# Gate-bias operations and weight sums later in their engines' orders, and an activation at the head of ScalarE's program

### What is the reference?

```python
h = layernorm(x)
q, k, v = rope(h @ wq), rope(h @ wk), h @ wv      # 16 query heads, 4 key heads, head size 8
x = x + softmax(causal(q @ k.T / sqrt(8))) @ v @ wo
h = layernorm(x)
w = top4_softmax(h @ router_w + router_b)         # of 16 experts
gate, up = h @ gate_up[e] + bias                  # even and odd columns
gate, up = min(gate, 7), clip(up, -7, 7)
x = x + sum_e w[e] * (((up + 1) * gate * sigmoid(1.702 * gate)) @ down[e] + down_b[e])
```

### Which lines change?

Three things move. The gate-bias operations `bl` go from behind `Kh.0` to behind `M.0.5` in VectorE's order. The four sums `ws` go from between the pairs to between the exponentials `E` in ScalarE's, and with them `flip` and `spread` (TensorE) and `wm`, `wtop`, `wsc` (VectorE), and by some places `hi` and the first `lo`. ScalarE's program begins with an exponential of one column of the zeroed tile `still`, into a new tile that nothing reads.

```diff
--- before.py
+++ after.py
@@ -60,10 +60,10 @@
 TILES = (3, 2, 1, 0)
 TENSOR_ORDER = """
 xt.B xt.A idle.0.2 q.B k r.B q.A r.A v idle.0.7 K.0 pr.B.0 pr.B.1 idle.0.3 K.1 M.0.0 M.0.1 idle.0.6 pr.B.2 M.0.2 M.0.3 pr.B.3
-M.0.4 pr.B.4 M.0.5 pr.B.5 pr.B.6 pr.B.7 M.0.6 M.0.7 M.1.0 flip pr.A.0 pr.A.1 spread pr.A.2 pr.A.3 pr.A.4 M.1.1 pr.A.5 T.0 M.1.2
+M.0.4 pr.B.4 M.0.5 pr.B.5 pr.B.6 pr.B.7 M.0.6 M.0.7 M.1.0 pr.A.0 pr.A.1 pr.A.2 pr.A.3 pr.A.4 M.1.1 pr.A.5 T.0 M.1.2
 M.1.3 pr.A.6 pr.A.7 M.1.4 idle.0.2 M.1.5 S.0.3.0 M.1.6 S.0.3.1 M.1.7 S.0.0.0 M.2.0 S.0.0.1 S.0.1.0 M.2.1 S.0.1.1 M.2.2 S.0.2.0
-M.2.3 T.1 M.2.4 S.0.2.1 M.2.5 idle.0.2 S.1.3.0 S.1.3.1 M.2.6 S.1.0.0 M.2.7 idle.0.1 M.3.0 S.1.0.1 S.1.1.0 M.3.1 S.1.1.1 M.3.2
-M.3.3 T.2 S.1.2.0 M.3.4 S.1.2.1 M.3.5 V.0.0 S.2.2.0 S.2.2.1 S.2.0.0 M.3.6 M.3.7 M.4.0 V.0.1 M.4.1 M.4.2 S.2.0.1 M.4.3 T.3 M.5.0
+M.2.3 T.1 M.2.4 S.0.2.1 M.2.5 idle.0.2 S.1.3.0 S.1.3.1 M.2.6 S.1.0.0 M.2.7 idle.0.1 M.3.0 flip S.1.0.1 S.1.1.0 M.3.1 S.1.1.1 M.3.2
+spread M.3.3 T.2 S.1.2.0 M.3.4 S.1.2.1 M.3.5 V.0.0 S.2.2.0 S.2.2.1 S.2.0.0 M.3.6 M.3.7 M.4.0 V.0.1 M.4.1 M.4.2 S.2.0.1 M.4.3 T.3 M.5.0
 S.2.1.0 S.2.1.1 M.5.1 V.0.2 M.5.2 M.5.3 T.4 S.3.2.0 M.6.0 M.6.1 S.3.2.1 S.3.0.0 S.3.0.1 V.0.3 T.5 S.3.1.0 S.3.1.1 S.4.1.0 M.7.0
 M.7.1 S.4.1.1 T.6 S.4.0.0 S.4.0.1 V.1.0 oT.0 S.5.1.0 S.5.1.1 S.5.0.0 V.1.1 onT.0 V.1.2 y.0 S.5.0.1 S.6.0.0 S.6.0.1 oT.1 V.2.0 T.7
 onT.1 V.2.1 y.1 x2.0 S.7.0.0 S.7.0.1 idle.3.2 oT.2 idle.3.7 onT.2 x2.1 idle.3.3 y.2 V.3.0 lg.0 oT.3 idle.4.5 x2.2 idle.4.2 onT.3
@@ -73,10 +73,10 @@
 """.split()
 
 SCALAR_ORDER = """
-xc.B xc.A k0 q0.B k1 vv q1.B q0.A Kl.0 pr.B.0 pr.B.1 q1.A ws.0 Kl.1 ws.1 pr.B.2 ws.2 pr.B.3 pr.B.4 ws.3 pr.B.5 pr.B.6 pr.B.7
-pr.A.0 pr.A.1 pr.A.2 pr.A.3 pr.A.4 pr.A.5 mT.0 pr.A.6 pr.A.7 E.0.3.0 E.0.3.1 E.0.0.0 E.0.0.1 E.0.1.0 E.0.1.1 E.0.2.0 mT.1 E.0.2.1
-E.1.3.0 E.1.3.1 E.1.0.0 hi.0 E.1.0.1 E.1.1.0 mT.2 E.1.1.1 E.1.2.0 E.1.2.1 hi.1 E.2.2.0 E.2.2.1 E.2.0.0 hi.2 E.2.0.1 hi.3 mT.3
-E.2.1.0 E.2.1.1 mT.4 E.3.2.0 E.3.2.1 E.3.0.0 E.3.0.1 oc.0 mT.5 E.3.1.0 E.3.1.1 E.4.1.0 E.4.1.1 mT.6 E.4.0.0 E.4.0.1 E.5.1.0
+xc.B xc.A k0 q0.B k1 vv q1.B q0.A Kl.0 pr.B.0 pr.B.1 q1.A Kl.1 pr.B.2 pr.B.3 pr.B.4 pr.B.5 pr.B.6 pr.B.7
+pr.A.0 pr.A.1 pr.A.2 pr.A.3 pr.A.4 pr.A.5 mT.0 pr.A.6 pr.A.7 E.0.3.0 E.0.3.1 E.0.0.0 E.0.0.1 ws.0 E.0.1.0 E.0.1.1 ws.1 E.0.2.0 mT.1 E.0.2.1 ws.2
+E.1.3.0 E.1.3.1 ws.3 E.1.0.0 E.1.0.1 E.1.1.0 mT.2 E.1.1.1 E.1.2.0 E.1.2.1 hi.0 E.2.2.0 E.2.2.1 E.2.0.0 hi.1 E.2.0.1 hi.2 mT.3
+E.2.1.0 hi.3 E.2.1.1 mT.4 E.3.2.0 E.3.2.1 E.3.0.0 E.3.0.1 oc.0 mT.5 E.3.1.0 E.3.1.1 E.4.1.0 E.4.1.1 mT.6 E.4.0.0 E.4.0.1 E.5.1.0
 E.5.1.1 E.5.0.0 onT.0 oc.1 E.5.0.1 E.6.0.0 E.6.0.1 mT.7 onT.1 oc.2 x2.0 E.7.0.0 E.7.0.1 onT.2 x2.1 oc.3 lexp.0 x2.2 onT.3 RU.0.0
 RG.0.0 RU.1.0 RG.1.0 lexp.1 x2.3 lexp.2 rT.0 RU.0.1 RG.0.1 lexp.3 RU.1.1 GL.0 RG.1.1 RU.2 GL.1 rT.1 RG.2 RU.3 GL.2 RG.3 RU.4 rT.2
 rT.3 GL.3 RG.4 RU.5 GL.4 RG.5 RU.6 GL.5 RG.6 GL.6 RU.7 RU.8 RG.7 GL.7 RG.8 RU.9 GL.8 RG.9 RU.10 GL.9 RG.10 RU.11 GL.10 RG.11 RU.12
@@ -84,10 +84,10 @@
 """.split()
 
 VECTOR_ORDER = """
-st.B st.A av.B av.A xn.B xn.A qc.B kc qs.B ka qa.B qc.A kl qs.A ql.B k2 qa.A q2.B ql.A Kh.0 bl q2.A Kh.1 M.0.0 M.0.1 M.0.2 M.0.3
-M.0.4 M.0.5 wm M.0.6 wtop M.0.7 wsc cut.0 M.1.0 M.1.1 mH.0 M.1.2 M.1.3 M.1.4 M.1.5 M.1.6 M.1.7 M.2.0 cut.1 M.2.1 M.2.2 mH.1 M.2.3
-M.2.4 M.2.5 M.2.6 M.2.7 M.3.0 cut.2 M.3.1 M.3.2 mH.2 M.3.3 M.3.4 M.3.5 lo.0 lo.1 M.3.6 M.3.7 M.4.0 cut.3 M.4.1 M.4.2 mH.3 M.4.3
-M.5.0 cut.4 M.5.1 M.5.2 mH.4 M.5.3 M.6.0 cut.5 M.6.1 lo.2 cut.6 mH.5 lo.3 lo.4 mH.6 lo.5 lo.6 on.0 M.7.0 M.7.1 lo.7 cut.7 x1.0
+st.B st.A av.B av.A xn.B xn.A qc.B kc qs.B ka qa.B qc.A kl qs.A ql.B k2 qa.A q2.B ql.A Kh.0 q2.A Kh.1 M.0.0 M.0.1 M.0.2 M.0.3
+M.0.4 M.0.5 bl M.0.6 M.0.7 cut.0 M.1.0 M.1.1 mH.0 M.1.2 M.1.3 M.1.4 M.1.5 M.1.6 M.1.7 M.2.0 cut.1 M.2.1 M.2.2 mH.1 M.2.3
+M.2.4 M.2.5 M.2.6 M.2.7 M.3.0 wm cut.2 wtop M.3.1 M.3.2 wsc mH.2 M.3.3 M.3.4 M.3.5 M.3.6 M.3.7 M.4.0 cut.3 M.4.1 M.4.2 mH.3 M.4.3
+M.5.0 cut.4 M.5.1 lo.0 M.5.2 mH.4 lo.1 M.5.3 M.6.0 cut.5 M.6.1 lo.2 cut.6 mH.5 lo.3 lo.4 mH.6 lo.5 lo.6 on.0 M.7.0 M.7.1 lo.7 cut.7 x1.0
 on.1 x2n.0 mH.7 x1.1 on.2 x2n.1 x1.2 x2n.2 lg.0 on.3 cs.0 rt.0 x1.3 x2n.3 lg.1 lg.2 cs.1 x2l.3 cs.2 lg.3 rt.1 cs.3 rt.2 rt.3 AC.0
 AC.1 bi.0 bi.1 AC.2 AC.3 bi.2 bi.3 AD.0 AC.4 AD.1 AC.5 AD.2 AC.6 AD.3 AD.4 AD.5 AC.7 AD.6 AC.8 AD.7 AC.9 AD.8 AC.10 AD.9 AC.11
 AD.10 AC.12 AD.11 AC.13 AD.12 AC.14 AD.13 AC.15 AD.14 AD.15
@@ -199,7 +199,7 @@
         ones_rows = con[:, 1280:1281]
         selq_s, selk_s = sb("selq_s", [P, NKK * NG, 3, P], U16), sb("selk_s", [P, 2, 3, P], U16)
         sel_q, sel_k = selq_s[:].bitcast(BF16), selk_s[:].bitcast(BF16)
-        still = sb("still", [P, S], BF16)
+        still, table_in = sb("still", [P, S], BF16), sb("table_in", [P, 1])
         wo_s, rw_s, rb_s = sb("wo_s", [P, D]), sb("rw_s", [P, E]), sb("rb_s", [P, E])
         gu_s, dn_s, dnb_s = sb("gu_s", [P, E, 2, FF]), sb("dn_s", [P, E, D]), sb("dnb_s", [E, D])
         gub_s = sb("gub_s", [P, E, 2])
@@ -623,6 +623,9 @@
         def _(act):
             a = nc.scalar
 
+            act.wait_ge(still_rdy, 1)
+            a.activation(table_in[:], still[:, 0:1], ACT.Exp)
+
             def tokens(h):
                 act.wait_ge(done[f"xt.{h}"], 1)
                 a.activation(xT[:, HALVES[h]], bank_xt[h][:, HALVES[h]], ACT.Copy).then_inc(done[f"xc.{h}"], 1)
```

### What did one profiled run look like?

The page is one execution under the profiler, slowest core; times in us unless marked ns, Lnnn a source line. Parts: engine busy times, 40 slices in busy tenths (PEclk is TensorE's granted clock), DMA queues, the critical chain, the costliest instruction groups (busy, mean ns, idle before and its releaser), DMA issues.

```text
span 130.7 us, 3103 instructions; the slowest of 8 cores (127.9 to 130.7 us)
## 1 busy us (share of the span) xinstructions
PE 111.5 (85%) x748; PEld 62.5 (48%) x748; DVE 93.9 (72%) x272; ACT 87.0 (67%) x165; POOL 41.3 (32%) x50
## 2 busy tenths in 40 slices
PE   5747965799999999998999778669999999999860
PEld 1223843366433424434333445444467867676650
DVE  0351682859999999999987637577328997878882
ACT  0023278675599998788877532759799879999900
POOL 6440000000030303020334621108485494767600
PEclk9975799869999999999999999975799999999999
DMA  2899986000000000000000000000000000000002
GB/s 65 135 257 309 338 263 264 10 3 0 5 0 0 5 0 0 3 0 5 0 0 3 5 0 0 5 0 0 5 0 0 3 3 5 0 0 0 0 5 80
DMA packets 2608, 5.79 MB, mean 44 GB/s; under 512 B 656, under 2 KB 2080, under 8 KB 2336
## 3 DMA queue, kind: packets, MB, share of 16 engines
q1 hardware_dynamic: 2592, 5.60, 14.8%
HBM read 5.33 MB, written 0.26 MB: 43 GB/s over the span
## 4 chain that ended last, share of the span: by engine, by line
PE 51%; DVE 17%; issue 11%; DMA 11%; SPq 5%; DVEq 1%; POOL 1%; POOLq 0%
PE ps_s L559 16%; DMA gub_s<-gate_up_b 11%; PE ps_s L440 5%; PE ps_m L611 5%; DVE negmax L863 5%; PE ps_s L487 3%; PE ps_o L501 3%; PE ps_x L611 3%; PE ps_m L460 3%; PE ps_o L611 2%; PE ps_m L458 2%; PE ps_s L460 1%; DVE acc L957 1%; DVE gu_lo L855 1%; DVE Qs L870 1%
## 5 line engine op out<-in xcount | busy, mean ns | idle before, releaser
L361 POOL TENSOR_SCALAR low<-low 128x512 f32<-128x512 f32 x16 | 23.8, 1485 | 16.1 <-ACT low L731 15.9
L346 POOL TENSOR_SCALAR_AFFINE_SELECT probs<-probs 128x1024 f32<-128x1024 f32 x8 | 8.8, 1104 | 51.9 <-ACT probs L689 51.9
L689 ACT ACTIVATE probs<-ps_s 128x512 f32<-128x512 f32 x40 | 21.4, 599 | 2.8 <-PE ps_s L487 2.4
L559 PE MATMUL ps_s<-x2hl,gu_hi 128*128 128x512 f16 (+2 forms) x72 | 21.6, 390 | 0.6 <-DVE x2hl L832 0.6
L863 DVE TENSOR_REDUCE negmax<-ps_m 128x1 f32<-128x512 f32 (+3 forms) x30 | 18.4, 636 | 1.5 <-PE ps_m L460 1.2
L731 ACT ACTIVATE low<-ps_s,up_b,w_neg 128x512 f32<-128x512 f32 (+2 forms) x18 | 13.0, 722 | 3.6 <-PE ps_s L559 3.6
L559 PE MATMUL ps_s<-x2hl,gu_lo 128*128 128x512 f16 (+2 forms) x36 | 13.9, 387 | 0.0
L721 ACT ACTIVATE glu<-ps_s,gate_b,w_neg 128x512 f32<-128x512 f32 (+2 forms) x18 | 13.0, 722 | 0.9
L945 DVE SCALAR_TENSOR_TENSOR acts<-low,glu 128x512 f32<-128x512 f32 x16 | 10.9, 683 | 2.6 <-ACT glu L736 2.5
L487 PE MATMUL ps_s<-Qs,Ks 128*128 128x512 bf16 x40 | 12.6, 380 | 0.0
L736 ACT ACTIVATE glu<-glu,limit 128x512 f32<-128x512 f32 x16 | 11.4, 715 | 0.5
(11 more groups left out here) (170 smaller groups left out, 196.2 us busy)
## 6 DMA issues: line engine op xcount, KB each, us to landing
gu_s<-gate_up SPq DMA_DIRECT2D x1, 2048.0 KB, 16.3
dn_s<-down SPq DMA_DIRECT2D x1, 1024.0 KB, 15.7
selq_s<-sel_q SPq DMA_DIRECT2D x1, 768.0 KB, 10.3
con<-consts SPq DMA_DIRECT2D x1, 640.5 KB, 7.9
X<-x SPq DMA_DIRECT2D x2, 128.0 KB, 3.4
out<-y_out SPq DMA_DIRECT2D x4, 64.0 KB, 1.6
selk_s<-sel_k SPq DMA_DIRECT2D x1, 192.0 KB, 8.0
w_s<-w_qkv SPq DMA_DIRECT2D x1, 176.0 KB, 4.3
```

The lines of the kernel that those rows point to most:

```text
L361: g.tensor_scalar(low[:, e % RING], low[:, e % RING], 2 * LIMIT, None, ALU.min).then_inc(clip_done, 1)
L559: last = mm(bank[:, at], w[:, e, which, :], x2hl[:, xp, at], start=(k == 0), stop=(k == 2))
L689: a.activation(probs[:, slot(t, j), kk, half, :], ps_s[:, s % SCORE_BANKS, :], ACT.Exp).then_inc(exp_done, 1)
```

### How fast was the old version?

| what | us |
|---|---|
| median of 3 runs | 131.14 (131.03 to 131.23) |
| profiled execution, span of its slowest core | 130.7 |
| spans of the 8 cores in it | 127.9 to 130.7 |
| TensorE busy | 111.5 |
| VectorE busy | 93.9 |
| ScalarE busy | 87.0 |
| GpSimd busy | 41.3 |

### What did the forecast say?

VectorE's maxima were taken to bound the kernel from 36 to 63 us. Earlier pairs 3.3 us, plus 1.0 for shorter pairs, less 1.0 for the sums, gave 3.3 us saved: 127.8 us, range 126.2 to 129.4.

### Faster or slower?

Run time went up by 2.4%.

The changed kernel took 133.68 us (median; 133.39 to 135.3) against 131.21 us (131.03 to 131.79) for the kernel before: ratio 1.0238, interval 1.0167 to 1.0309. It is slower by about 2.5 us; the profiled execution took 133.39 us, and its slowest core's span is 131.9 us. Medians and ranges take in all executions; ratios and intervals leave out those that a lower clock on some cores made longer, among them the profiled one of the changed kernel, so its cores 5 to 7, which kept the full clock from 30 to 60 us, are given apart where that matters.

The account below looks back on a forecast made before the run.

Parts of the forecast that it names:

- the early gain: Ahead of the attention stage: the query-key pairs resume some 3.3 us earlier, and perhaps 1 us more comes from shorter pairs.
- The table load's 1.28 us: Head of ScalarE's program: loading the table while input is on its way brings all up to the keys about 1.2 us earlier.
- VectorE's 2.32 us wait for the gate biases' input: VectorE before the high keys: moving the gate-bias operation back removes this wait and saves about 2.1 us.
- shorter pairs 1 us more: Query-key pairs: the four sums leave them and the TensorE gap before the low clock shrinks, perhaps 1 us more.
- the price of the sums, 1.0 us: Attention stage on ScalarE: four sums, 4.2 us, meet 3.2 us of idle time, so 1.0 us has no room.
- The strongest way to the other side: Attention stage: scores turn ScalarE-bound, all 4.2 us of sums push them, early gain lost; about 132.5 us, chance of slower 0.06.

### Why was the prediction wrong?

**The outcome and its main cause.** The kernel was forecast at 127.8 us, faster by 3.3, and took 133.68 us against 131.21, slower by 2.5 us. The main cause is that the sums of the expert weights, and with them all that hangs on their result, now stand in the attention stage, where VectorE, TensorE and ScalarE were all nearly full. With the sums back among the query pairs and the chain behind them at its old places, but the gate biases still late and the activation still at the head, the kernel took 128.49 us, 0.978 of the kernel before.

**Right: the early gain.** The table load's 1.28 us and VectorE's 2.32 us wait for the gate biases' input were forecast to bring the pairs 3.3 us forward, and shorter pairs 1 us more. The last high keys came 4.5 us earlier (21.51 to 16.97 us, median of the cores; 3.5 to 4.5 us over all five kernels that have both moves), and the pairs took 0.4 us less (10.13 to 9.76). One thing was missed here: the table load's 1.2 us, summed as a gain of its own, was worth nothing alone. With the activation at the head as the only change the keys' product was ready at about 17.3 us, but the high keys still waited for the gate biases' input until 21.3 us, and the time was 131.69 us against 131.41, no gain. That trace shows a second wait that ends at nearly the same time: ScalarE waited for the weights' transfer until 19.42 us in front of the first sum, and so ended the second key copy behind it at 21.15 us only. The change took that sum out of the way as well. What the gate-bias move is worth without the other two was not run.

The Trainium skill, "ScalarE: Activation LUTs", section "What ACT_TABLE_LOAD costs", gives about 1,283 ns for a table load and about 1,380 ns of drain beside it for every switch to a different set. The traces agree on the load, 1.28 us, and show no drain behind it, so the measured 1.28 us is the price here: the next activation starts 1.29 us after the load's start before the change (9.13 to 10.42 us) and 1.30 us after it (1.54 to 2.84 us).

**Wrong: the price of the sums, 1.0 us.** This is the term that failed: where 1.0 us was forecast, the runs showed 6.9. It took four sums at 1.05 us, 4.2 us, and subtracted 3.2 us of ScalarE's idle time from 36 to 63 us. The stage between the first and the eighth turned maxima grew by 6.9 us, from 36.98 to 43.92 (medians; 43.2 on the cores with the full clock). Three things were left out:

- The idle time was counted over 27 us, but the sums were put into 8 us of it, between exponentials from 33 to 41 us. The comparable windows before, 36 to 42 and 42 to 48 us (that kernel runs about 5 us later), had ScalarE busy 5.53 and 5.72 of 6.00 us: 0.75 us of room, not 3.2. The scaled weight that stood there at 42.75 us and moved behind made room for 1.14 us more, which is still far from 4.2. With sums of 64 columns in place of 1,024 the four activations shrank by 3.2 us (4 times 1.05 to 0.26 us), and the stage by 3.2 us, to 40.75 us. Part of that is TensorE's clock: on the slowest core it was granted at 0.72 from 42 to 48 us, after 2.53 us of work in the 6 us ahead. Three cores kept the full clock from 30 to 60 us, one of them after 2.37 us of work, and still took 43.19 to 43.22 us for the stage, 2.4 us above the 40.75, and the others 43.51 to 44.37 us; so the clock is 1.2 us at most and not the main cause.
- The sums were priced as ScalarE's time alone, but a chain through three engines hangs on them: addition, transpose, maximum, broadcast, scale. Each engine takes its jobs in order, so TensorE stood 1.83 us at the transpose, and the scores behind it ran at 41.59 us. With the addition, transpose, maximum, broadcast and scale behind the third turned maxima the same scores ran at 39.84 us (on a core whose first turned maxima came 0.2 us later), and the wait at the transpose was 0.86 us; but other waits came beside it, and the kernel took 133.47 us. At neither of the two places that were tried in the stage did the chain's delay go. With short sums, 3.5 us of loss are left beside the kernel with the sums among the pairs (40.75 less 37.25); less the next item, about 2.2 us are the chain's and the short sums' own (four at 0.24 us of ScalarE). That share is worked out; no run isolated it.
- The scaled and low weights move too, and were not priced. With the sums among the pairs and only these weights late, the stage took 1.3 us more (38.57 against 37.25 us), behind the fourth turned maxima (18.67 against 17.34). By the trace two low weights at 0.75 us come to a place where VectorE has almost no gap (one, of 0.30 us, from 49.3 to 62.7 us), while the place that they left got no faster (third to fourth turned maxima 7.95 us with and without them).

Another 0.3 us of the 6.9 came with the activation at the head and not with the sums (last section).

**The other side was named, and its chance was too small.** The strongest way to the other side was ScalarE pacing the scores, with all 4.2 us of the sums and the early gain lost in waits, 132.5 us; a slower kernel had a chance of 0.06. The outcome fell on that side, but not by that way alone: ScalarE's time in the sums was a little less than half of the loss (3.2 of 6.9 us), and the early gain was not lost, as the 128.49 us with the sums back among the pairs show. The same rows that gave VectorE 25.57 of 27.00 us busy gave ScalarE 23.82: a forecast that adds 4.2 us to an engine with 3.2 us free should have given this more.

### What carries over to other kernels?

Idle time is room for new work only in the stretch where the work is put: sum it there, in windows no longer than the work, and not over the whole stage. When an operation moves, all that waits for its result moves with it through the order of each engine; price that chain, and the place that the chain leaves as well as the one it comes to. Where two waits end at nearly the same time, removing one alone can show nothing, as the first activation alone did here, so the parts of such a change are best tried in pairs too.

### What was not expected?

- In every run with the activation at the head of ScalarE's program the time between the seventh and the eighth turned maxima was 7.94 to 7.98 us (median of the cores), against 7.66 us before, though the orders are the same there. With that activation alone, ScalarE sits 0.34 us between the eviction of the second tile's values and the next exponential, whose scores had begun 0.8 us earlier; before the change it went on at once:

```profile
65.89 0.60 ACT L696 ACTIVATE oT<-ps_o 128x512 f32<-128x512 f32 x1 [0.75 <-PE ps_o L501]
66.83 1.58 ACT L692 ACTIVATE probs<-ps_s 128x512 f32<-128x512 f32 x3 [0.34 <-PE ps_s L487]
```

  The rows are of the kernel with that activation alone. No run tells why. It is about 0.3 us, as much as that kernel's median is above the one of before (131.69 against 131.41).
- The measured time lies 1.49 to 1.59 us above the longest span of a core in every execution here whose spans are on record. A profile's span beside the median of other executions is no sign of time outside the span.
